# Identity products in TensorE's last waits, and one VectorE copy moved, in a four-layer attention kernel

## The edit

A helper multiplies the 128x128 identity with itself, in fp32, into a PSUM bank that nothing reads in this state: twice into bank 3 after the first pair's output product, four times into bank 7 after the first pair's turn, five times after the second pair's turn. In VectorE's list the copy of unit 7's half stands ahead of the scaling of the fourth layer's first pair.

```diff
+    KEPT_BUSY = 4, 5
...
+                def keep_busy(bank, count):
+
+                    for _ in range(count):
+                        pe.matmul(banks[bank][:, 0:P], G.ident[:, :], G.ident[:, :], start=True, stop=True)
...
                 latent_outputs(0)
+                keep_busy(3, 2)
                 latent_outputs(1)
                 open_result()
-                for p in range(PAIRS):
+                for p, count in enumerate(KEPT_BUSY):
                     turn_outputs(p)
+                    keep_busy(PSUM_BANKS - 1, count)
                 hidden()
                 result()
...
                 invert(5)
+                move_turned(7)
                 normalize(2)
-                move_turned(7)
                 invert(6)
                 invert(7)
                 normalize(3)
```

## The program it belongs to

```python
x = _L0_xattn_ref(x, ctx_2048, ...)
x = _L1_xattn_ref(x, ctx_2048, ctx_2048, ...)
x = _L2_xattn_ref(x, ctx_2048, mask_Bx1xSxS2_ff0, ...)
x = _L3_xattn_ref(ctx_2048, x, mask_BxS2_ik0, ...)

# the fourth, which the change touches
def _L3_xattn_ref(x, latents, attention_mask, ...):
    residual = latents
    h = jnp.concatenate([x, latents], axis=1)
    q = (latents @ q_w + q_b).reshape(b, k_len, NH, DH)
    kv = (h @ kv_w + kv_b).reshape(b, p + k_len, NH, DH, 2)
    ...
    attn = jax.nn.softmax(attn.astype(jnp.float32), axis=-1).astype(q.dtype)
    attn_out = jnp.einsum('bhkn,bnhd->bkhd', attn, v).reshape(b, k_len, H)
    attn_out = attn_out @ out_w + out_b + residual
    out = rmsnorm(attn_out, postnorm_w)
    out = jax.nn.gelu(out @ mlp_w1 + mlp_b1) @ mlp_w2 + mlp_b2
    return out + residual
```

## Where the time went without the edit

| before | |
|---|---|
| time, median of 2 runs | 239.26 us (238.97 to 239.56) |
| the profiled execution's own time | 238.82 us |
| its span on the slowest core, core 0 | 237.3 us |
| spans of the 8 cores | 235.5 to 237.3 us |
| core 3's span | 237.0 us |
| busy: PE, DVE, ACT, POOL | 217.8, 145.8, 130.7, 115.6 us |
| core 0, PE busy and granted clock, 215 to 220 us | 3.02 of 5 us, 0.92 |
| the same, 220 to 225 us | 5.00 of 5 us, 0.50 |
| the same, 225 to 230 us | 5.00 of 5 us, 0.90 |
| core 3, granted clock, 220 to 221, 221 to 222, 222 to 225, 225 to 226 us | 1.00, 0.84, 0.50, 0.95 |

### One profiled run, no edit

How to read it: one execution, slowest core, us unless ns; L and a number is a source line. 1 busy time by engine, 2 the same in 40 slices (tenths; PEclk the granted TensorE clock), 3 DMA queues, 4 the chain that set the end, 5 groups by cost and what they waited for, 6 DMA issues and landing times. The chain is left out here.

```text
span 237.3 us, 5216 instructions; the slowest of 8 cores (235.5 to 237.3 us)
## 1 busy us (share of the span) xinstructions
PE 217.8 (92%) x2102; PEld 193.8 (82%) x2102; DVE 145.8 (61%) x292; ACT 130.7 (55%) x245; POOL 115.6 (49%) x84
## 2 busy tenths in 40 slices
PE   7989999998999999999999999799776899796994
PEld 7889887998999999699898999579655677583994
DVE  0699656636673855764668755315279878985251
ACT  2369756366855564836595365688158125543340
POOL 4265999744747049964753947540460069102000
PEclk9999999999999999999999999999999999999599
DMA  5994956399858523674154203100000000000001
GB/s 145 287 313 175 356 173 202 99 325 280 249 88 322 177 86 94 177 201 145 26 178 168 89 6 108 66 0 3 1 0 3 0 3 0 3 6 3 0 3 44
DMA packets 9599, 27.30 MB, mean 115 GB/s; under 512 B 1667, under 2 KB 2917, under 8 KB 9318
## 3 DMA queue, kind: packets, MB, share of 16 engines
q1 hardware_dynamic: 9142, 26.34, 35.6%
q10 hardware_dynamic: 432, 0.61, 0.9%
HBM read 26.67 MB, written 0.28 MB: 114 GB/s over the span
## 5 line engine op out<-in xcount | busy, mean ns | idle before, releaser
L319 POOL TENSOR_TENSOR g_w_lo<-g_w_raw,g_w_hi 128x1024 fp32r<-128x1024 f32 x35 | 84.1, 2420 | 51.0 <-ACT g_w_hi L610 50.9
L610 ACT ACTIVATE g_w_hi<-g_w_raw 128x1024 fp32r<-128x1024 f32 x40 | 41.5, 1062 | 3.4 <-PE psum L394 1.9
L411 PE MATMUL psum<-g_w_hi,first_ot_hi 128*128 128x256 f32 x80 | 23.4, 292 | 0.0
L411 PE MATMUL psum<-g_w_hi,first_ot_lo 128*128 128x256 f32 x80 | 22.5, 281 | 0.0
L411 PE MATMUL psum<-g_w_lo,first_ot_hi 128*128 128x256 f32 x80 | 22.5, 281 | 0.0
L877 DVE SCALAR_TENSOR_TENSOR first_ot_lo<-psum,g_cols,first_ot_hi 128x256 fp32r<-128x256 f32 x32 | 13.4, 476 | 7.7 <-ACT first_ot_hi L729 7.7
L634 ACT ACTIVATE first_q_sb<-psum,g_cols 128x256 f32<-128x256 f32 x32 | 13.2, 475 | 8.9 <-PE psum L381 8.9
L381 PE MATMUL psum<-first_feat_hi,g_w_hi 128*128 128x256 f32 x80 | 16.7, 290 | 0.5 <-ACT first_act_raw L644 0.5
L381 PE MATMUL psum<-first_feat_hi,g_w_lo 128*128 128x256 f32 x80 | 16.0, 281 | 0.0
L381 PE MATMUL psum<-first_feat_lo,g_w_hi 128*128 128x256 f32 x80 | 15.9, 281 | 0.0
L729 ACT ACTIVATE first_ot_hi<-psum,g_cols 128x256 fp32r<-128x256 f32 x32 | 13.1, 484 | 4.9 <-PE psum L479 4.8
(11 more groups left out here) (219 smaller groups left out, 552.1 us busy)
## 6 DMA issues: line engine op xcount, KB each, us to landing
g_w_raw<-in_stream SPq DMA_DIRECT2D x40, 512.0 KB, 4.6
first_v_spread<-v_rows SPq DMA_DIRECT2D x2, 1024.0 KB, 6.4
g_wq<-in_wq SPq DMA_DIRECT2D x2, 256.0 KB
g_wo<-in_wo SPq DMA_DIRECT2D x2, 256.0 KB
first_ctx_tok<-in_ctx_tok ACTq DMA_DIRECT2D x1, 256.0 KB, 4.8
g_x_res<-in_x_tok SPq DMA_DIRECT2D x1, 256.0 KB, 4.6
g_ctx_f<-in_ctx_f ACTq DMA_DIRECT2D x1, 256.0 KB, 7.1
first_w<-in_w SPq DMA_DIRECT2D x1, 256.0 KB, 6.8
```

Of the source, the lines that this page charges most:

```text
L319: pool.tensor_tensor(lo, G.w_raw[:, n % RAW_RING, :], hi.bitcast(F32), ALU.subtract).then_inc(G.low_by_pool, 1)
L411: mm = pe.matmul(o_ps[:, p, :], x, w, start=False, stop=final)
L610: act.activation(halves(n)[0], G.w_raw[:, n % RAW_RING, :], ACT.Copy).then_inc(G.w_high, 1)
```

## Expected

The slowest core's serial last stage, with TensorE at half clock, was taken as the bound. Core 3 wins 1.5 us and sets the end; a gain of 1.8 to 2 us takes 239.3 to 237.4 us, range 236.3 to 239.4.

## On the chip

The kernel now needs 0.95% less time.

The changed kernel took 237.35 us (median of 27 runs; the kernel before 239.64 us, median of 26). The ratio is 0.9905 with a 95% interval of 0.9886 to 0.9925: 2.3 us, or 1%, faster. Medians in this text are over all executions, and ratios leave out the slow ones, in which a whole die ran at a lower clock or the time was over 1.5% above the fastest of the same kernel.

The account below looks back on a forecast made before the run.

Parts of the forecast that it names:

- The size: Hidden layer: low clock costs core 0 about 2.8 us, core 3 1.5 us; gain 1.8 to 2 us in all.
- The products fit into the waits: TensorE's last waits: groups of about 0.45, 0.9 and 1.15 us just fit, with 0 to 0.2 us of delay.
- The change fills the three waits: Identity products fill TensorE's waits of 0.45, 0.88 and 1.10 us before second output product, second turn and hidden layer.
- Where the clock is low: TensorE's clock is at half (1.2 GHz) in the three waits, until about 226 us, mid hidden layer.
- The swap: VectorE's reordered copy starts the last context up to 0.17 us sooner, about cancelling the products' 0 to 0.2 us delay.
- Which core sets the end: Core 3, at half clock for only 3.4 us, gains 1.5 us and ends last near 235.5; core 0 near 234.5.
- The rival, a clock that falls in spite of the products: Last wait: clock still falls, its five products take twice as long, ending 1 us after data is ready: 240.3 us.

## Afterwards

### Why the prediction was right, and where it missed

**The main cause.** The products of the identity with itself in TensorE's last waits keep its granted clock at its upper level (2.4 GHz) through the hidden layer, where it was at its lower one (1.2 GHz) for part of it before. The 48 hidden products took 7.16 to 8.51 us before and 5.80 us on all eight cores after. No other stretch of the slowest core's end got shorter; on two other cores, whose clock had fallen earliest, the stretch ahead of the hidden layer went from 6.86 to some 6.60 us. With the eleven products and VectorE's copy in its old place the kernel took 237.12 us against 240.09 (ratio 0.9897, 0.9847 to 0.9946); with the copy moved and no product it took 241.29 us against 240.09 (ratio 1.0046, 0.9995 to 1.0096), with the clock low as before. With the copy moved and only the four products between the turns (the transposes of the two pairs' scaled results) it took 236.89 us against 239.98 (ratio 0.985, 0.9754 to 0.9945). The Trainium skill, TensorE: Matmul & The Clock Gate, section "What's actually happening", says that the array's clock depends on how busy it has been, and that "the default state is throttled, and activity releases the throttle". By that rule, the traces agree: 11 products whose results nothing reads took the clock from 0.984 to 0.993 up to 0.998 to 1.000.

**The size: right, with some luck in the level.** The prediction read 0.119 us for a product at the upper clock and about 0.213 at the lower one, and took 2.8 us for the most affected core and 1.5 us for core 3. Measured, by the hidden layer before and after: 8.51 - 5.80 = 2.7 us and 7.31 - 5.80 = 1.5 us. It also said that what counts is the slowest core, so that 1.8 to 2 us would be left of it, and forecast 237.4 us. It came to 237.35. That the two agree to 0.1 us is partly luck: the forecast went down from 239.3 us, the median of two executions of the kernel before, and over 26 of them it is 239.64, so the gain was 2.3 us and not 1.8 to 2. By the interval of the ratio it is 1.8 to 2.7 us, so the forecast gain is not ruled out.

**The products fit into the waits: right.** One identity product was taken as 0.23 us; in the profile after, five take 1.28 us and four 1.06, so one more costs 0.22. Delay of 0 to 0.2 us was allowed for, and it was none: 6.60 to 6.62 us from the first output product to the hidden layer after, 6.60 at least before.

**"The change fills the three waits" as the thing that holds the clock: too broad.** The prediction treated the three groups as one. The group of four between the turns was enough, in the two executions measured. The group of two behind the first output product alone did not change the time (240.18 us, ratio 1.0022, 0.9975 to 1.0068). With the last group left out all cores stayed at 0.998 or more (236.33 us, one run), though that wait is the longest, 1.10 us. One, two and two products also held it (237.95 us, one run). Whether the group of four is needed is not shown: no kernel left it out and kept the last one. All these kernels have the copy moved.

**Where the clock is low: read too simply.** The prediction had it at half in all three waits. On the slowest core before the change it was at 1.00 until 219 us, through the first two of them, and fell in the last one, ahead of the hidden layer (0.71 in the window 219.0 to 219.5 us). It fell between the two turns on two cores, in the last wait on four, and after the hidden layer had begun on two. The sum does not use this step.

**The swap: mis-sized, and the step behind it incomplete.** It was said that the last context, unit 7's products with the values and with ones, would start up to 0.17 us sooner. It started 0.34 us sooner after turn 7, the transposes of unit 7 (core 3: 211.84 - 209.88 = 1.96 us against 213.00 - 210.70 = 2.30). But TensorE then paused inside that context with no engine named, and the first output product came 3.86 us after turn 7 on most cores where it had been 3.37 or 3.65. Measured from start to start in one execution of each kernel, the pause was there on 8 of 16 cores in the two kernels with the copy in its old place, and on all 48 cores of the six with the copy moved. Its mean over all cores was 0.15 us with the copy in its old place and 0.49 us with the copy moved, 0.34 us more, and that is the whole of the 0.33 us by which the context starts sooner. From turn 7 to the output product it took 3.52 us on average without the move and 3.53 with it, though the mean of a single execution with it went from 3.39 to 3.76. That the swap comes to nothing beside the products was forecast, but for the wrong reason, so this part was luck: it was to be cancelled by a small delay from the products, which did not occur.

**Which core sets the end: wrong core, right kind of reason.** The prediction named core 3, at 235.5 us, as the one that had less half clock to win back. In the profiled execution it was core 1, at 236.0 us, with the latest start of turn 7, 211.05 us. These starts lay 1.7 us apart before and 2.6 us apart after; what spreads them lies earlier in the program and was not tried.

**The rival, a clock that falls in spite of the products:** in most executions it did not. In four, one or two cores still fell, with mean clocks of 0.991 or 0.993 there and all others at 0.997 or more. Three of these took 238.6 to 239.2 us, which fits the prediction's remark that one core that still drops takes much of the gain back. The fourth took 240.23 us, the time that the prediction gave for this rival (240.3); whether the products ran late there, as that rival has it, no trace shows.

### What to carry to other kernels

Where TensorE works in short pieces ahead of a long dense stretch, read the granted clock through that stretch in small windows and on every core: the cost of the idle time sits mostly in the dense stretch, not in the waits themselves. Products that nothing reads can fill a wait for free if they end before its data comes; size them by the rows, fill one wait after another, and leave out a group at a time to find which are enough. Work that starts sooner wins nothing if the engine then pauses for longer: read such a stretch from start to start, as a pause can lie hidden under the modelled end of the row ahead.

### What the runs showed that was not expected

**The longest wait, left empty, did no harm alone.** With the wait of 1.10 us ahead of the hidden layer empty, all eight cores kept the clock as long as the wait of 0.88 us between the turns was filled (three executions of two kernels). With both empty and only the first wait filled, all eight cores fell in the profiled execution, and 59 of 64 over eight executions. Whether the place of the wait decides or the sum of the idle time was not told apart: the two kernels also differ in how much is filled, four products or two. What the kernel before adds is that on two cores the clock fell between the turns, before the last wait had begun, so that no product in the last wait could have prevented that.

**The clock can fall after TensorE is back at work, and at another moment on each core.** Core 3 before the change started the hidden layer at 220.96 us and was at 1.00 until 221; between 221 and 222 us it fell to half. On core 2 it was 0.96 in the window 216 to 217 us and 0.50 in the next, two microseconds ahead of its hidden layer (219.27 us). The section "What's actually happening" of the Trainium skill, TensorE: Matmul & The Clock Gate, says that how much runs cold varies from run to run with where the work falls in time. The traces agree: of eight cores that did the same work four were at half clock for 3.4 us and four for 6.8 (mean clocks of 0.993 and 0.984 to 0.986 over some 236 us), and core 1 of the kernel before had 0.986 in some executions and 0.993 in others.

**A pause at one fixed place.** It comes behind the 22nd product of the last context in all eight kernels, the one before the change included, where it does not show as idle time. From start to start its length is often 0.27, 0.54 or 0.82 us, with some between (0.06 to 0.83 us where the copy is moved). On core 3 after the change a block of instructions was moved by DMA at about 210.0 us, as turn 7 began, 2.4 us ahead of it. The Trainium skill, Runtime: NRT & Kernel Launch, section "Instruction fetch mechanics", says that engines refill their instructions in blocks, a cost mostly hidden. That this is the pause was not shown: core 0 before the change, which made none, had the same transfer at the start of its turn 7, at about 210 us. Why an earlier start of the context makes the pause longer stays open too.
